# The stage between two expert loops, worked in groups of 4 columns instead of 8, and a weight load moved behind the last fetch

**Trace summary.** The page is one execution under the profiler, slowest core; times in us unless marked ns, Lnnn a source line. Parts: engine busy times, 40 slices in busy tenths (PEclk is TensorE's granted clock), DMA queues, the critical chain, the costliest instruction groups (busy, mean ns, idle before and its releaser), DMA issues.

```text
span 574.6 us, 11030 instructions
## 1 busy us (share of the span) xinstructions
PE 441.0 (77%) x2935; PEld 380.8 (66%) x2935; DVE 280.8 (49%) x1026; ACT 287.3 (50%) x706; POOL 247.9 (43%) x257
## 2 busy tenths in 40 slices
PE   3599999464999999999910473968995398989991
PEld 2266769464999999999910352756885287777781
DVE  6977347886344444544403353245158335445440
ACT  3384665941566666666510111031628176767760
POOL 2630000065444444454357777600003357777752
PEclk9799899555899999999965578879985589999996
DMA  6900000030122222222284111203024622222220
GB/s 179 291 0 2 0 1 2 1 148 14 48 66 64 73 65 64 64 64 64 56 254 137 51 53 52 54 0 74 1 58 84 114 60 80 65 78 67 70 57 1
DMA packets 46396, 38.46 MB, mean 67 GB/s; under 512 B 7085, under 2 KB 41146, under 8 KB 46112
## 3 DMA queue, kind: packets, MB, share of 16 engines
q1 hardware_dynamic: 38928, 21.94, 13.9%
q0 software_dynamic: 7440, 16.19, 11.2%
HBM read 24.99 MB, written 13.57 MB: 67 GB/s over the span
## 4 chain that ended last, share of the span: by engine, by line
PE 47%; POOL 14%; DMA 13%; DVE 12%; issue 10%; ACT 1%; POOLq 1%; DVEq 0%; SPq 0%; ACTq 0%
PE bank L717 13%; PE bank L708 11%; POOL ws L492 10%; DMA xg<-rows,src 9%; PE bank L687 5%; PE bank L567 4%; PE bank L701 3%; PE bank L611 3%; DMA rows<-xd 2%; PE bank L579 2%; POOL result L524 2%; PE bank L645 2%; PE bank L624 1%; DVE stats L1060 1%; PE bank L596 1%
## 5 line engine op out<-in xcount | busy, mean ns | idle before, releaser
L517 POOL DMA_INDIRECT xg<-rows,src x110 | 108.5, 986 | 97.7 <-PE bank L701 45.8
L717 PE MATMUL bank<-ws,hidden 128*128 128x128 f32 x880 | 122.2, 282 | 0.0
L708 PE MATMUL bank<-xgT,hidden 128*128 128x128 f32 x880 | 119.9, 281 | 0.1
L708 PEld LDWEIGHTS bank<-xgT,hidden 128*128 128x128 f32 x880 | 110.5, 197 | 0.5 <-issue 0.5
L717 PEld LDWEIGHTS bank<-ws,hidden 128*128 128x128 f32 x880 | 107.6, 193 | 3.3
L508 POOL TENSOR_TENSOR xpad_lo<-xpad_lo,signed_id 128x576 fp32r<-128x576 f32 (+1 forms) x12 | 20.3, 1692 | 150.2 <-DVE xpad_lo L1186 150.2
L492 POOL DMA_INDIRECT ws<-by_slot,pos_i x64 | 61.1, 954 | 29.1 <-issue 19.2
L957 ACT ACTIVATE hidden<-w 128x512 f32 x110 | 70.0, 637 | 5.2 <-issue 3.3
L1353 DVE TENSOR_SCALAR y<-bank,wt 128x128 f32<-128x128 f32 x71 | 24.9, 351 | 81.5 <-PE bank L717 81.5
L947 ACT ACTIVATE hidden<-bank 128x512 f32<-128x512 f32 x71 | 42.4, 597 | 44.4 <-PE bank L708 44.4
L942 ACT ACTIVATE hidden<-bank,b_cols 128x128 f32<-128x128 f32 x156 | 44.6, 368 | 29.8 <-PE bank L708 29.7
(11 more groups left out here) (167 smaller groups left out, 683.1 us busy)
## 6 DMA issues: line engine op xcount, KB each, us to landing
w<-in_L_ffn_W SPq DMA_DIRECT2D x16, 512.0 KB, 6.2
by_slot<-y SPq DMA_DIRECT2D x71, 64.0 KB
rows<-xd SPq DMA_DIRECT2D x4, 1040.0 KB, 6.9
X<-in_x SPq DMA_DIRECT2D x8, 256.0 KB, 5.4
rows<-X SPq DMA_DIRECT2D x2, 1024.0 KB, 7.5
xg<-rows,src POOLq DMA_INDIRECT x110
ws<-by_slot,pos_i POOLq DMA_INDIRECT x64, 2.5
result<-y,to POOLq DMA_INDIRECT x39, 2.3
```

Source lines behind the costliest of these rows:

```text
L517: pool.indirect_dma_start(out=xg[t.u][:, 0:ROWS[l]], out_offset=None, in_=rows[l], in_offset=bass.IndirectOffsetOnAxis(ap=src[t.u][:, 0:1] ...
L708: ins = pe.matmul(to_, w1_tile[t.r][:, k * P:(k + 1) * P], xgT[t.r][:, :], start=True, stop=True)
L717: ins = pe.matmul(p_y[t.r][:, 0:P], hT[t.r][:, k * P:(k + 1) * P], w2_tile[t.r][:, k, :], start=(k == 0 and not l), stop=(k == FC - 1))
```

**Timings so far.**

- time, median of 3: 576.89 us (576.35 to 576.97)
- the profiled execution's own time: 577.11 us
- its span in the trace: 574.6 us
- TensorE busy, matmuls: 441.0 us (77%)
- VectorE busy: 280.8 us (49%)
- ScalarE busy: 287.3 us (50%)
- GpSimd busy: 247.9 us (43%)
- the 64 fetches, on GpSimd: 61.1 us busy, 954 ns each
- the convolution's first third, matmuls: 27.3 us for 72, 543 ns each
- mean granted TensorE clock: 0.856

**Task.**

```python
x = x + attention(_ln_c(x))                        # layer 0
t = t + _L0_ffn_ref(_ln_t(t), Wg, W1, W2)          # 8 experts, the best 2 of each token
x = _from_tokens(t, x)
x = x + _L1_conv_ref(_ln_c(x), kernel, bias)       # 3x3 convolution, 8 channel groups
t = _to_tokens(x)
t = t + _L1_ffn_ref(_ln_t(t), Ws, bs, W1, b1, W2, b2)   # 8 experts, the best one of each token
```

**Change tried.** Each group of 4 columns gets a normalisation of its own (conv0 to conv3 in each half), VectorE taking two of its columns and ScalarE the other two. The small arrays of statistics grow from two sets to four. TensorE, ScalarE and VectorE run in a new order: a group is normalised, turned and padded once it is fetched, and the turning back, the router's work of half 0 and most of its own normalisation stand ahead of the last groups of half 1. The two stores of X and the load of layer 1's weights change places in the queue: half 0's store, then a wait for the last fetch, the weights, and half 1's store.

```diff
+            if stage.startswith("conv"):
+                g = int(stage[-1])
+                return slice(4 * g, 4 * g + 4)
...
+            if stage.startswith("conv"):
+                g = int(stage[-1])
+                return ((g, range(4 * g, 4 * g + 2)),) if who == "D" else ((g, range(4 * g + 2, 4 * g + 4)),)
...
             store_rows(0)
             store_outputs()
+            store_residual(0)
+            sp.wait_ge(y2_loaded[1][3], 4 * 16)
             load_experts(1, W1b, W2b)
-            for s in range(HALVES):
-                store_residual(s)
+            store_residual(1)
             store_rows(1)
...
 # TensorE
-            for g in (0, 1):
-                turn_half("CT", 0, "conv", g)
+            turn_half("CT", 0, "conv", 0)
+            turn_half("CT", 0, "conv", 1)
             convolve(0, 0)
-            for g in (2, 3):
-                turn_half("CT", 0, "conv", g)
+            turn_half("CT", 0, "conv", 2)
+            turn_back(0, 0)
             convolve(0, 1)
+            turn_half("CT", 0, "conv", 3)
+            turn_back(0, 1)
+            convolve(0, 2)
+            convolve(0, 3)
+            turn_back(0, 2)
             turn_half("CT", 1, "conv", 0)
-            convolve(0, 2)
-            turn_half("CT", 1, "conv", 1)
-            convolve(0, 3)
-            turn_half("CT", 1, "conv", 2)
-            turn_back(0, 0)
-            convolve(1, 0)
-            turn_half("CT", 1, "conv", 3)
-            for b in (1, 2, 3):
-                turn_back(0, b)
-
-            convolve(1, 1)
-            turn_back(1, 0)
+            turn_back(0, 3)
             for g in range(4):
                 turn_tokens(1, 0, g)
-            convolve(1, 2)
             for g in range(4):
                 logits(1, 0, g)
+            turn_half("CT", 1, "conv", 1)
+            convolve(1, 0)
+            turn_half("CT", 1, "conv", 2)
+            turn_back(1, 0)
+            turn_tokens(1, 1, 0)
+            convolve(1, 1)
+            turn_half("CT", 1, "conv", 3)
             turn_back(1, 1)
-            turn_tokens(1, 1, 0)
+            convolve(1, 2)
+            turn_tokens(1, 1, 1)
+            logits(1, 1, 0)
             convolve(1, 3)
...
 # VectorE
+            def prepare(s, g):
+                add_choices(s, g)
+                normalise(f"conv{g}", s, 1e-6)
+
+            for g in range(4):
+                prepare(0, g)
+                pad(0, g)
+                if g >= 2:
+                    add_convolved(0, g - 2)
+                    convolved_statistics(0, g - 2)
+            prepare(1, 0)
...
+            prepare(1, 1)
+            pad(1, 1)
+            choices(1, 0)
+            for g in (2, 3):
+                prepare(1, g)
+                pad(1, g)
+                add_convolved(1, g - 2)
+                convolved_statistics(1, g - 2)
```

More of the change, by code:

```diff
@@ L64 @@
     + [("RT0", 0, 1, "D")] + [("RT0", 0, g, "A") for g in (2, 3)] + [("RT0", 1, g, "A") for g in range(4)]
[L65 to L69, removed]
+    + [("CT", 0, g, "D") for g in range(3)] + [("CO", 0, 0, "D"), ("CT", 0, 3, "D")]
+    + [("CO", 0, 1, "D"), ("CO", 0, 2, "D"), ("CT", 1, 0, "D"), ("CO", 0, 3, "D")] + [("RT1", 0, g, "A") for g in range(4)]
+    + [("CT", 1, 1, "D"), ("CT", 1, 2, "D"), ("CO", 1, 0, "D"), ("RT1", 1, 0, "A"), ("CT", 1, 3, "D")]
+    + [("CO", 1, 1, "D"), ("RT1", 1, 1, "A"), ("CO", 1, 2, "D"), ("RT1", 1, 2, "A"), ("CO", 1, 3, "D"), ("RT1", 1, 3, "A")]
 )
@@ L133, in program @@
         nothing = sb("nothing", [P, 1])
-        stats = sb("stats", [P, 2, NT, 6])
-        ln = sb("ln", [P, 2, 7, NT])
+        stats = sb("stats", [P, 4, NT, 6])
+        ln = sb("ln", [P, 4, 7, NT])
         kmax = sb("kmax", [P, HALVES, 4, HEADS])
@@ L281, in program, with space, last_in_space @@
             [("attn0", 0), ("attn1", 0), ("attn", 1)] + [("ffn0", s) for s in range(HALVES)]
-            + [(f"conv{i}", s) for s in range(HALVES) for i in range(2)] + [("ffn1", s) for s in range(HALVES)])}
+            + [(f"conv{g}", 0) for g in range(4)] + [("conv0", 1), ("ffn1", 0)]
+            + [(f"conv{g}", 1) for g in range(1, 4)] + [("ffn1", 1)])}
+        def space(n):
+            (stage, s), = (norm for norm, i in NORMS.items() if i == n)
+            if stage.startswith("conv"):
+                return int(stage[-1]) % 2
+            return 2 + s if stage == "ffn1" else n % 2
+        def last_in_space(n):
+            return max((i for i in NORMS.values() if i < n and space(i) == space(n)), default=None)
         def normal(stage, s):
@@ L295, in wait_normal @@
             if (stage, s) not in NORMS:
-                stage = f"{stage}{g // 2}"
+                stage = f"{stage}{g if stage == 'conv' else g // 2}"
             for who in ("D", "A"):
@@ L785, in _ @@
             pe.wait_ge(split_ready, 3)
-            for g in (0, 1):
-                turn_half("CT", 0, "conv", g)
+            turn_half("CT", 0, "conv", 0)
+            turn_half("CT", 0, "conv", 1)
             convolve(0, 0)
-            for g in (2, 3):
-                turn_half("CT", 0, "conv", g)
+            turn_half("CT", 0, "conv", 2)
+            turn_back(0, 0)
             convolve(0, 1)
-            turn_half("CT", 1, "conv", 0)
-            convolve(0, 2)
-            turn_half("CT", 1, "conv", 1)
-            convolve(0, 3)
-            turn_half("CT", 1, "conv", 2)
-            turn_back(0, 0)
-            convolve(1, 0)
-            turn_half("CT", 1, "conv", 3)
-            for b in (1, 2, 3):
-                turn_back(0, b)
-            convolve(1, 1)
-            turn_back(1, 0)
+            turn_half("CT", 0, "conv", 3)
[3 more added lines that the diff above has]
+            turn_back(0, 2)
+            turn_half("CT", 1, "conv", 0)
+            turn_back(0, 3)
             for g in range(4):
                 turn_tokens(1, 0, g)
-            convolve(1, 2)
             for g in range(4):
                 logits(1, 0, g)
+            turn_half("CT", 1, "conv", 1)
[5 more added lines that the diff above has]
+            turn_half("CT", 1, "conv", 3)
             turn_back(1, 1)
-            turn_tokens(1, 1, 0)
+            convolve(1, 2)
+            turn_tokens(1, 1, 1)
+            logits(1, 1, 0)
             convolve(1, 3)
             turn_back(1, 2)
-            turn_tokens(1, 1, 1)
-            logits(1, 1, 0)
-            turn_back(1, 3)
             logits(1, 1, 1)
             turn_tokens(1, 1, 2)
+            turn_back(1, 3)
+            logits(1, 1, 2)
             turn_tokens(1, 1, 3)
-            logits(1, 1, 2)
             logits(1, 1, 3)
@@ L840, in root @@
                 act.wait_ge(var_ready, n + 1)
-                act.activation(ln[:, n % 2, 4, norm_tiles(stage)], ln[:, n % 2, 3, norm_tiles(stage)], ACT.Sqrt).then_inc(sd_ready, 1)
+                act.activation(ln[:, space(n), 4, norm_tiles(stage)], ln[:, space(n), 3, norm_tiles(stage)], ACT.Sqrt).then_inc(sd_ready, 1)
             def normalise(stage, s, parts=None):
@@ L851, in normalise @@
                         ins = act.activation(normal(stage, s)[:, t, :], X[:, s, t, :], ACT.Identity,
-                                             scale=ln[:, n % 2, 5, t:t + 1], bias=ln[:, n % 2, 6, t:t + 1])
+                                             scale=ln[:, space(n), 5, t:t + 1], bias=ln[:, space(n), 6, t:t + 1])
                     ins.then_inc(xn_ready["A"], 1)
@@ L1011, in _ @@
             act.wait_ge(padding, 4)
[L1012 to L1021, removed]
+            def prepare(s, g):
+                root(f"conv{g}", s)
+                normalise(f"conv{g}", s)
+            for g in range(4):
+                prepare(0, g)
+                pad(0, g)
+                if g:
+                    take_convolved(0, g - 1)
+            prepare(1, 0)
+            take_convolved(0, 3)
             pad(1, 0)
-            take_convolved(0, 2)
+            turned_tokens(1, 0)
+            root("ffn1", 0)
+            normalise("ffn1", 0)
+            prepare(1, 1)
             pad(1, 1)
-            take_convolved(0, 3)
+            take_convolved(1, 0)
+            prepare(1, 2)
             pad(1, 2)
+            turned_tokens(1, 1, (0,))
+            take_convolved(1, 1)
+            prepare(1, 3)
             pad(1, 3)
[L1028 to L1032, removed]
             take_convolved(1, 2)
-            turned_tokens(1, 1, (0,))
+            turned_tokens(1, 1, (1,))
             take_convolved(1, 3)
-            turned_tokens(1, 1, (1, 2, 3))
+            turned_tokens(1, 1, (2, 3))
             root("ffn1", 1)
@@ L1059, in statistics @@
                 for t in range(4 * g, 4 * g + 4):
-                    ins = v.bn_stats(stats[:, NORMS[stage, s] % 2, t, :], X[:, s, t, :])
+                    ins = v.bn_stats(stats[:, space(NORMS[stage, s]), t, :], X[:, s, t, :])
                 if 4 * g + 4 == norm_tiles(stage).stop:
@@ L1066, in variances @@
                 n = NORMS[stage, s]
-                if n >= 2:
```

(32 more changed lines are left out.)

**Effect.** The kernel now needs 0.54% more time.

| | before | after |
|---|---|---|
| time, median of 11 runs each | 576.89 us | 581.14 us |
| ratio of after to before | | 1.0054, 95% interval 1.0031 to 1.0078 |
| the profiled execution's own time, its span | 577.11, 574.6 us | 583.38, 581.6 us |
| mean granted TensorE clock | 0.856 | 0.857 |

The kernel became half a per cent slower; 555 us had been forecast.

The account below looks back on a forecast made before the run. Fetches bound the stage up to 373.68 us, TensorE behind them. Two remaining convolutions gave 407 us, TensorE's total work 405; with 1 to 2 us of gaps 408.5, 22 us less: 555 us, between 549 and 563.

Parts of the forecast that it names:

- Up to the last fetch the old kernel was bound by the fetches, behind it by TensorE: Stage before the ranks: fetches bound it up to 373.68 us, then TensorE, busy 45.84 of 48 us at clock 0.93.
- Two convolutions are left behind the last fetched group: Behind 382.5 us: convolution 8.3 us, turns and logits about 1.3, convolution 8.3, tail 6.5; ranks at 407 us instead of 430.
- TensorE's work is 84.2 us, plus 1 to 2 us of gaps: TensorE's total work from about 321 us ends at 405 us without gaps; with 1 to 2 us added, 408.5.
- the forecast end of the stage, 408.5: Start of the ranks, from the close bounds 407 and 405 us plus 1 to 2 us of gaps; 22 us less.
- The new stage is denser, so the clock holds: Stage before the ranks: the clock rose to 0.93 in the densest stretch, so half clock was held unlikely in a denser stage.
- the way to a slower kernel: Shorter bursts keep TensorE at half clock: 84.2 us becomes 145, ending at 466, for 613 us; chance of slower 0.03.
- The moved load of the weights does no harm: Weights' load starts near 374 us, is over well before the second loop needs it, and leaves the first fetches alone.

**Why the prediction was wrong.**

The forecast was 555 us, from 549 to 563, with 0.95 for faster; measured were 581.14 us against 576.89, a ratio of 1.0054 (1.0031 to 1.0078).

**Main cause.** ScalarE takes its instructions in the order in which they are written, and the change put the copy of each finished convolution ahead of the square root that the next group's normalising needs. The next group's normalising, turning and padding could therefore only begin when the running convolution had ended, although its variance had been there for 5 us (ready at 339.8, its root taken at 345.0, right behind a copy that had waited 9.99 us). With only this order on ScalarE turned round, the kernel took 559.95 us (ratio 0.9704, 0.9667 to 0.9742), 20 us less than with the change as it is. The Trainium skill says in "TensorE: Matmul & The Clock Gate", section "Architectural detail: the array is 16× 32×32, not 1× 128×128", that ScalarE and VectorE are strict first-in first-out. This trace agrees, by the same three numbers.

**Up to the last fetch the old kernel was bound by the fetches, behind it by TensorE: right, as far as its rows show.** Before, a convolution waited for pairs of groups, and four of the eight ran behind the last fetch. The fetches kept their pace (954 and 962 ns each), and the first convolution began at 321.6 us, where the forecast had 321.

**Two convolutions are left behind the last fetched group, which gives 407 us for the start of the ranks (the matmuls that number each expert's tokens): the step that failed.** It put the third of the four convolutions of half 1 at 382.5 us. It began at 411.1, because it and four of the convolutions ahead of it had each waited for a root on ScalarE. The forecast's sums have only the fetches and TensorE in them; ScalarE (50% busy) was put at nothing, and its new order was not walked through.

**TensorE's work is 84.2 us, plus 1 to 2 us of gaps: the same miss in numbers.** From 321 us to the ranks TensorE was idle for 22.4 us, where the forecast end of the stage, 408.5, leaves 3.3, and the work took 90.6 us instead of 84.2. These 19.1 and 6.4 us are the 25.5 us between 408.5 and 434.0, where the ranks began.

**The new stage is denser, so the clock holds: wrong, and about half of the loss.** The mean granted clock in the last stretch was 0.81, against 0.93 before. Nor was the stage much denser: TensorE was busy for 80% of it (90.6 of 113 us), against 79% before (84.2 of 107 us). Behind a gap of 4.4 us the first nine matmuls of a convolution took 4.21 us instead of 2.5. With all orders as in the change and five of the gaps filled with matmuls that nobody reads, the kernel took 567.54 us, a ratio of 0.9847 (0.9798 to 0.9896), 11.9 us less, of which 9.2 us show in this stage. Behind a filled gap of 4.3 us the nine matmuls took 2.58 us, at a granted clock of 1.00. "TensorE: Matmul & The Clock Gate" of the Trainium skill, section "Part 1: The HAM clock gate (the "warmup" mystery)", says that "the default state is throttled, and activity releases the throttle"; by that, filler work should keep the clock up, and behind the filled gaps the trace agrees. It does not agree everywhere: in the same trace the clock fell to 0.50 at about 366 us while TensorE was busy with router matmuls without a break. The forecast had named half clock as the way to a slower kernel, but as something that came to the whole stage with shorter bursts, at 613 us, and not as a price for each wait.

**The moved load of the weights does no harm: right.** With the load back at its old place the ratio was 1.0053 (1.0020 to 1.0085), against 1.0054 (1.0031 to 1.0078).

**A second, smaller cause** is a gap of 17 us between the convolutions of the two halves. There the second group of half 1 stood behind half 0's remaining work on both engines: VectorE added it at 371.6 us, though its last fetch was begun at 353.4 and had landed by about 356 (an estimate with the median of 2.5 us that a fetch took to land), and ScalarE then took its root behind 6.3 us of normalising half 0's rows. With the group prepared ahead of all that remained of half 0, and nothing else changed, the kernel took 572.60 us (0.9934), 6.9 us less than after. With both reorderings in full it took 564.33 us (0.9806), more than with the first alone, because the copies of two convolutions that were over at 353.0 us then ran only at 356.6, behind the root of a group that was just landing. With ScalarE's new order kept and the group placed between the two, behind the copies and ahead of the rows, it took 555.32 us (0.9643, 0.9596 to 0.9689), and the stage 88.2 us, where the forecast had 87.5 (321 to 408.5). So the forecast time was within reach of the idea, with other orders on ScalarE and VectorE.

The span of the profiled run grew by 7.0 us. The ranks ended 3.7 us later, at 437.6 instead of 433.9, and the store of the rows behind them took 15.1 instead of 12.5 us. No run was made for the store, but five of the six other kernels keep its place in the queue and the moved load, and took 12.4 to 13.6 us for it in their profiled runs; the one with the filled gaps, which has every order of the change, took 12.5. So the 15.1 us are no fixed price of the change; the profiled run of after is also 2.2 us above the median of its kernel.

**What to carry to other kernels.**

When work is cut into finer pieces that overlap, walk through the queue of every engine in order, also of those that are half idle: an instruction that waits for the long operation must not stand ahead of one that the next piece needs, nor a wait for a fetch ahead of copies that are ready. Count a wait of TensorE like those of 2.2 us here twice, once for its length and once for the matmuls that run at half clock behind it. Order the queue by when inputs become ready, not by which piece they belong to.

**What the runs showed of the hardware.**

- The clock's price of a gap. In after, behind 4.4 us (330.8 to 335.2) in which TensorE was busy for 1.67 us and idle for 2.24 us in one stretch, the granted clock was 0.50 for the next 4.0 us. In the kernel with ScalarE's order turned round, with gaps of 0.34 and 0.56 us in 2.1 us it stayed at 1.00 (2.1 us with 1.22 us busy), for convolution after convolution.
- The clock also fell with TensorE busy. In the kernel with the filled gaps TensorE ran router matmuls (128x8) without a break from 363.7 to 368.5 us, and in the midst of them the granted clock went from 1.00 to 0.50. The windows of that kernel (length, busy us of PE, PEld, DVE, ACT, POOL, then PEclk, DMA share, GB/s):

```profile
362.00:364.00 2.00, 1.81 (x16) 1.43 (x14) 1.47 (x9) 1.78 (x4) 1.39 (x3) 1.00 0.62 178
364.00:366.00 2.00, 2.00 (x19) 2.00 (x18) 1.32 (x4) 1.47 (x5) 1.50 (x2) 0.93 1.17 226
366.00:368.00 2.00, 2.00 (x11) 2.00 (x11) 1.86 (x10) 2.00 (x6) 1.58 (x2) 0.50 1.31 174
```

- The same wait, two clocks. Behind those router matmuls and the 18 fills TensorE waited 1.48 us, and the convolution began at full clock, 2.58 us for its first nine matmuls. In the last kernel, the one that took 555.32 us, router matmuls and a turn stand ahead of the same wait of 1.48 us, and the first nine took 4.21 us at a clock of 0.50. So that wait alone does not bring the clock down; what does was not tried.
- Filler can beat waiting: 46 useless matmuls took 11.9 us off the kernel by the ratios, 9.2 us of them in this stage.
